# Last expert stage of a four-layer graph network: batched transposed router, assignment inverted on TensorE, rows gathered and results scattered tile by tile

### What is the reference?

```python
def _L1_ffn_ref(x, gate_w, gate_b, W1, b1, W2, b2):
    B, T, D, H, E = (16, 128, 256, 512, 8)
    xf = x.reshape(-1, Dd)
    logits = xf @ gate_w + gate_b
    probs = jax.nn.softmax(logits, axis=-1)
    top2_vals, top2_idx = jax.lax.top_k(probs, 2)
    cw = jnp.zeros((N, Ee)).at[jnp.arange(N)[:, None], top2_idx].add(top2_vals)
    def step(acc, params):
        w1, bb1, w2, bb2, we = params
        h = jax.nn.gelu(xf @ w1 + bb1, approximate=False)
        return (acc + we[:, None] * (h @ w2 + bb2), None)
    out, _ = jax.lax.scan(step, jnp.zeros_like(xf), (W1, b1, W2, b2, cw.T))
...
x = x + _L1_ffn_ref(_layernorm(x, axis=-1)[None], ...)[0]
```

### What was edited?

All of it is in the last stage, except that `prepare` fills 4 MB and not 7 MB of `xd_buf` with zeros (the top-1 layer still needs those).

- **Router**: the 25 tiles go in 7 groups of up to 4 (`QUADS`). All are normalised first, into a buffer that holds all of them; the 8 transposes of a group go to two PSUM banks, ACT copies 512 columns at a time, and the gate's 8 columns are now the weights while 512 nodes stream. The scores come out as 8 rows by 512 columns, DVE adds the bias (`lt`), and one small transpose per tile turns them back into `ps_l`, which is copied once. ACT's queue stores the normalised rows to a new table `xn_tab` in DRAM, one DMA per group.
- **Assignment**: no row is sent. DVE splits each pair's place into partition and tile, makes one-hot matrices of both for 10 pairs of a partition at a time (`hot_p`, 128 wide, and `hot_t`, 56 wide, times a code of node and choice), and TensorE sums 50 products into `ps_found`: the code of the pair at each place. From it come the row to gather (`from_i`) and the row to write (`to_i`; empty places get rows of their own behind the results). The softmax shares are computed after the table of experts.
- **Expert loop**: the same compute steps, as straight code. POOL gathers each tile from `xn_tab` (8 buffers), and scatters each result tile to row 2 x node + choice of `ye_buf` (6 buffers), 12 tiles behind. The table of experts is read into registers once.
- **Collect**: SP waits for all result DMAs, then loads both results of each node in node order, 5 tiles at a time, into the room of the weights; DVE adds as before.

```diff
-        xd_buf = dram("xd_buf", (max(EXP0 * CAPR + NPAD, NTOP2 * P), D))
+        xd_buf = dram("xd_buf", (EXP0 * CAPR + NPAD, D))
         yd_buf = dram("yd_buf", (EXP0 * CAPR, D))
-        ye_buf = dram("ye_buf", (NTOP2 * P, D))
+        xn_tab = dram("xn_tab", (NPAD, D))
...
-            xd_v = K["xd_buf"][0:NTOP2 * P, :].rearrange("(g p k) d -> g p k d", p=P, k=8)
-            for g in range(NTOP2 // 8):
+            xd_v = K["xd_buf"][0:EXP0 * CAPR, :].rearrange("(g p k) d -> g p k d", p=P, k=8)
+            for g in range(EXP0 * CAPR // (8 * P)):
...
+        xn = t("xn", [P, NT, D], F32)
+        xt = t("xt", [P, 2, 2, QUAD * P], F32)
+        lt = t("lt", [EXP1, 2, QUAD * P], F32)
...
+        xin = t("xin", [P, XR, D], F32)
...
+            sp.wait_ge(s_yp, NTOP2)
+            for k in range(YR):
+                sp.wait_ge(s_yst[k], 16 * len(range(k, NTOP2, YR)))
+            for g in range(NB):
+                t0, t1 = g * CT, min(g * CT + CT, NT - 1)
+                sp.dma_start(results(g)[:, 0:t1 - t0, :, :],
+                             y_rows[t0 * P:t1 * P, :, :].rearrange("(t p) k d -> p t k d", p=P)).then_inc(s_got[g], 16)
...
-            def send(s, u, i, _):
-                n = NLAST if isinstance(s, int) and s == NT - 1 else P
-                pool.wait_ge(s_to, 2 * s + 2)
-                pool.nop(nofuse=True)
-                for k in range(2):
-                    pool.indirect_dma_start(K["xd_buf"], bass.IndirectOffsetOnAxis(ap=to_i[0:n, u, k:k + 1], axis=0),
-                                            xn[0:n, u, :], None).then_inc(s_sent[u], 16)
...
+            pool.wait_ge(s_from, 2)
+            pool.wait_ge(s_xnst, 16 * len(QUADS))
+            LAG = XR + 4
+            for s in range(NTOP2 + LAG):
+                if s < NTOP2:
+                    wait(pool, s_xp, s - XR + 1)
+                    pool.indirect_dma_start(xin[:, s % XR, :], None, K["xn_tab"],
+                                            bass.IndirectOffsetOnAxis(ap=from_i[:, s:s + 1], axis=0)
+                                            ).then_inc(s_xin[s % XR], 16)
+                if s >= LAG:
+                    r = s - LAG
+                    pool.wait_ge(s_yc, r + 1)
+                    pool.indirect_dma_start(K["ye_buf"], bass.IndirectOffsetOnAxis(ap=to_i[:, r:r + 1], axis=0),
+                                            yout[:, r % YR, :], None).then_inc(s_yst[r % YR], 16)
...
+            for g, quad in enumerate(QUADS):
+                n = len(quad) * P
+                act.wait_ge(s_xt, g + 1)
+                wait(act, s_lp, g - 1)
+                for k in range(2):
+                    act.activation(xt[:, g % 2, k, 0:n], ps_xn[g % 2][k][:, 0:n], ACT.Copy).then_inc(s_xtc, 1)
+                act.wait_ge(s_xn, quad[-1] + 1)
+                act.dma_start(K["xn_tab"][quad[0] * P:(quad[-1] + 1) * P, :].rearrange("(t p) d -> p t d", p=P),
+                              xn[:, quad[0]:quad[-1] + 1, :]).then_inc(s_xnst, 16)
...
+            for g in range(len(QUADS) + 3):
+                if g < len(QUADS):
+                    quad = QUADS[g]
+                    pe.wait_ge(s_xn, quad[-1] + 1)
+                    wait(pe, s_xtc, 2 * g - 2)
                     for k in range(2):
+                        for j, tile in enumerate(quad):
+                            mm = pe.transpose(ps_xn[g % 2][k][:, j * P:(j + 1) * P], xn[:, tile, k * P:(k + 1) * P],
+                                              ident[:, :])
                     mm.then_inc(s_xt, 1)
+                if 1 <= g <= len(QUADS):
+                    v = g - 1
+                    n = len(QUADS[v]) * P
+                    pe.wait_ge(s_xtc, 2 * v + 2)
+                    wait(pe, s_lt, v - 1)
                     for k in range(2):
+                        mm = pe.matmul(ps_y[v % 2][0:EXP1, 0:n], gate[:, k, :], xt[:, v % 2, k, 0:n],
+                                       start=(k == 0), stop=(k == 1))
+                    mm.then_inc(s_lp, 1)
+                if g >= 3:
+                    v = g - 3
+                    pe.wait_ge(s_lt, v + 1)
+                    for j, tile in enumerate(QUADS[v]):
+                        mm = pe.transpose(ps_l[:, tile * EXP1:(tile + 1) * EXP1], lt[:, v % 2, j * P:(j + 1) * P],
+                                          ident[0:EXP1, 0:EXP1])
+                    mm.then_inc(s_back, 1)
...
+            for g in range(NB):
+                pe.wait_ge(s_onehot, g + 1)
+                for k in range(2 * CT):
+                    mm = pe.matmul(ps_found, hot_p[:, g % 2, k, :], hot_t[:, g % 2, k, :],
+                                   start=(g == 0 and k == 0), stop=(g == NB - 1 and k == 2 * CT - 1))
+                mm.then_inc(s_code, 1)
...
+            for v, quad in enumerate(QUADS):
+                n = len(quad) * P
+                dve.wait_ge(s_lp, v + 1)
+                wait(dve, s_back, v - 1)
+                dve.tensor_scalar(lt[:, v % 2, 0:n], ps_y[v % 2][0:EXP1, 0:n], gate_b[:, :], None, ALU.add
+                                  ).then_inc(s_lt, 1)
...
+            for g in range(NB):
+                wait(dve, s_code, g - 1)
+                o.did(dve.tensor_tensor(hot_p[:, g % 2, :, :], numbers(K["iota_f"], P), spread(part_f, g, P), ALU.is_equal))
+                o.did(dve.tensor_tensor(hot_t[:, g % 2, :, :], numbers(iota_t, NTOP2), spread(tile_f, g, NTOP2),
+                                        ALU.is_equal))
+                o.then()
+                dve.tensor_tensor(hot_t[:, g % 2, :, :], hot_t[:, g % 2, :, :], spread(code, g, NTOP2), ALU.mult
+                                  ).then_inc(s_onehot, 1)
...
+            dve.wait_ge(s_code, NB)
+            dve.tensor_copy(found[:, :], ps_found).then_inc(s_found, 1)
+            dve.wait_ge(s_found, 1)
+            o.did(dve.tensor_scalar(empty[:, :], found[:, :], 0.0, None, ALU.is_equal))
+            o.did(dve.tensor_scalar(from_i[:, :], found[:, :], -1.0, 0.0, ALU.add, ALU.max))
+            o.then()
+            o.did(dve.tensor_tensor(empty[:, :], empty[:, :], dump[:, :], ALU.mult))
+            dve.tensor_scalar(from_i[:, :], from_i[:, :], 1, None, ALU.logical_shift_right).then_inc(s_from, 1)
+            o.then()
+            o.did(dve.scalar_tensor_tensor(out=empty[:, :], in0=found[:, :], scalar=-1.0, in1=empty[:, :],
+                                           op0=ALU.add, op1=ALU.add))
+            o.then()
+            dve.tensor_copy(to_i[:, :], empty[:, :]).then_inc(s_from, 1)
...
+            for s in range(NT):
+                g, j = divmod(s, CT)
+                rows = slice(0, NLAST if s == NT - 1 else P)
+                if j == 0:
+                    dve.wait_ge(s_got[g], 32 if g == NB - 1 else 16)
+                for k, count in enumerate((s_one, s_sum)):
+                    if k:
+                        dve.wait_ge(s_one, s + 1)
+                    dve.scalar_tensor_tensor(out=x[rows, s, :], in0=results(g)[rows, j, k, :],
+                                             scalar=share[rows, s, k:k + 1], in1=x[rows, s, :], op0=ALU.mult, op1=ALU.add
+                                             ).then_inc(count, 1)
```

387 lines of the change are left out of this document (170 added, 217 removed).

### What did one profiled run look like?

The page is one execution under the profiler, slowest core; times in us unless marked ns, Lnnn a source line. Parts: engine busy times, 40 slices in busy tenths (PEclk is TensorE's granted clock), DMA queues, the critical chain, the costliest instruction groups (busy, mean ns, idle before and its releaser), DMA issues. The chain is left out here.

```text
span 3160.9 us, 60071 instructions
## 1 busy us (share of the span) xinstructions
PE 2312.0 (73%) x15090; PEld 1721.7 (54%) x15091; DVE 2183.7 (69%) x8253; ACT 1066.1 (34%) x3566; POOL 1523.6 (48%) x1506
## 2 busy tenths in 40 slices
PE   2786667787754899600879999999999982609990
PEld 0664333333334555400569999999999971506660
DVE  9996677666653211143779999999999989434453
ACT  1000100000000222100458888888888871201110
POOL 0223777777767777776044444444444410060006
PEclk6787776655555899855989999999999985559995
DMA  5401333533451334111333333333333332422214
GB/s 179 146 20 22 90 91 98 146 102 98 102 77 49 106 123 118 34 52 30 114 90 75 72 74 75 75 74 73 75 75 74 73 69 85 146 80 63 63 56 129
DMA packets 272960, 268.21 MB, mean 85 GB/s; under 512 B 147403, under 2 KB 228999, under 8 KB 272289
## 3 DMA queue, kind: packets, MB, share of 16 engines
q0 software_dynamic: 63616, 145.86, 17.7%
q1 hardware_dynamic: 204322, 114.71, 13.0%
q10 hardware_dynamic: 4736, 4.29, 0.4%
HBM read 196.38 MB, written 68.34 MB: 84 GB/s over the span
## 5 line engine op out<-in xcount | busy, mean ns | idle before, releaser
L1639 POOL DMA_INDIRECT l_rows<-xl_tab,l_ra x440 | 463.8, 1054 | 497.6 <-DMA l_ra<-rec_a 393.9
L790 PE MATMUL c_ps<-c_rows,c_hot 128*128 128x256 f32 x864 | 433.9, 612 | 176.3 <-DVE c_hot L917 78.2
L772 POOL DMA_INDIRECT c_rows<-h_tab,c_rec x432 | 454.0, 1051 | 144.4 <-issue 96.3
L1033 POOL DMA_INDIRECT rec_a<-m_stage_r,m_stage_i x390 | 385.9, 990 | 118.9 <-issue 116.5
L790 PEld LDWEIGHTS c_ps<-c_rows,c_hot 128*128 128x128 f32 x864 | 194.9, 277 | 414.8 <-DVE c_hot L917 256.1
L1783 DVE CUSTOM_DVE_ANT_0 l_junk<-l_ps_lb,l_pen 128x256 bf16<-128x256 f32 x880 | 319.4, 420 | 5.9 <-PE l_ps_lb L1745 4.4
L924 DVE TENSOR_TENSOR x_sb<-x_sb,c_ps 128x256 f32 x432 | 181.6, 420 | 190.7 <-PE c_ps L790 177.7
L1702 PE MATMUL l_bank_l<-g_att_d,l_rz 128*128 128x4 f32 x1760 | 238.3, 256 | 4.0 <-ACT l_rz L1689 1.6
L1677 ACT ACTIVATE l_val<-l_rows,l_val 128x64 f32<-128x64 f32 x880 | 234.2, 337 | 7.1
L1667 ACT ACTIVATE g_acc<-g_acc,l_cexp x880 | 234.0, 345 | 1.1 <-issue 0.9
L1702 PEld LDWEIGHTS l_bank_l<-g_att_d,l_rz 128*128 128x128 f32 x1760 | 219.3, 191 | 20.9 <-ACT l_rz L1689 6.1
(11 more groups left out here) (478 smaller groups left out, 5704.4 us busy)
## 6 DMA issues: line engine op xcount, KB each, us to landing
m_w<-in_L_ffn_w SPq DMA_DIRECT2D x16, 1024.0 KB, 9.2
rec_a<-p_blank SPq DMA_DIRECT2D x110, 102.0 KB, 2.4
l_ra<-rec_a SPq DMA_DIRECT2D x220, 51.0 KB, 2.1
e_w<-in_L_ffn_W SPq DMA_DIRECT2D x16, 512.0 KB, 9.7
xd_buf<-attr_mid SPq DMA_DIRECT2D x7, 1024.0 KB, 11.5
e_xin<-xd_buf SPq DMA_DIRECT2D x56, 128.0 KB, 2.1
ye_buf<-e_yout SPq DMA_DIRECT2D x56, 128.0 KB, 1.7
l_rows<-xl_tab,l_ra POOLq DMA_INDIRECT x440, 3.0
```

The source lines that it names most:

```text
L772: pool.indirect_dma_start(rows[:, u, :], None, K["h_tab"], bass.IndirectOffsetOnAxis(ap=rec[:, n % RSLOTS, k, 0:1].bitcast(I32), axis=0)). ...
L790: pe.matmul(ps[s % NB][:, :], hot[:, u, :], rows[:, u, :], start=True, stop=True).then_inc(s_agg, 1)
L1033: pool.indirect_dma_start(K["rec_a"], bass.IndirectOffsetOnAxis(ap=stage_i[:, u, k:k + 1], axis=0), stage_r[:, u, k, :], None).then_inc(s_ ...
L1639: pool.indirect_dma_start(rows[:, u, j, :], None, K["xl_tab"], bass.IndirectOffsetOnAxis(ap=ra[:, u, j, A_SRC:A_SRC + 1].bitcast(I32), axi ...
```

### How fast was the old version?

| | us |
|---|---|
| median of 3 runs (lowest, highest) | 3166.48 (3164.11, 3168.03) |
| the profiled execution | 3162.6 |
| its span, first to last instruction | 3160.9 |
| router, from the first normalised tile to the first reduction of the scores | 50.60 |
| routing, to the last place | 14.87 |
| send, to the first tile copied for the experts | 72.38 |
| expert loop, to the last tile of results | 233.42 |
| collect and output | 76.06 |

### What did the forecast say?

TensorE was taken to bound the router and expert loop, with send and collect only moving rows by index. Gains 26.5 + 1.8 + 46.1 + 0 + 36.1 = 110.5 off 3166.5 gave 3056 us, range 3044 to 3080.

### Faster or slower?

New time over old: 0.9666, so faster.

The changed kernel takes 3059.38 us (median; 3058.41 to 3060.61) where the kernel before took 3166.09 beside it: a ratio of 0.9666, 95% interval 0.9654 to 0.9678, or 106.7 us less. The forecast was 3056, with a range of 3044 to 3080.

The account below looks back on a forecast made before the run.

Parts of the forecast that it names:

- Router: Router stretch: 1.4 + 19.1 + 2.3 + 1.3 = 24.1 us, full clock after 4.5 us at half; gain 26.5.
- the first paragraph: On what bounds the kernel: in the router TensorE, costliest the gate, 357 ns per pass of 8 columns.
- Routing: Stretch after the router, 14.9 us: moving the block of shares on DVE away gains 1.8.
- Assignment: Replaces the send of 72.4 us: 26.3 us in all, gain 46.1.
- the two lengths in the earlier trace rows: `prepare`'s one-hot products: 20 passes take 2.44 us at full clock, 4.53 at half; only the first group taken at half.
- all groups at half clock: Rival in the assignment: clock low throughout the one-hot part, 25.6 us for 18.6, 7.0 more, 3063; chance 0.05.
- The one-hot part: Five one-hot groups in the assignment, first at half clock and then at DVE's pace: 18.6 us.
- Expert loop: Loop of 233.4 us: TensorE's work per tile unchanged at 4.10 us, POOL's DMAs covered; gain 0.
- POOL's 2.54 us: Expert loop: two indirect DMAs per tile at 0.97 busy plus 0.30 of issue each, under a tile's 4.10.
- Collect: Collect and output, 76.1 us before: 40.0 with loads in node order at the weight loads' rate; gain 36.1.
- DVE's tile: Collect: 25 tiles at 1.01 us each on DVE, 25.3 us, with four of the loads running under them.

Follow-up runs that it names:

- narrow: New kernel with the gate multiplied per tile as before, its 8 columns streaming and the bias added in the one copy of the scores: 3068.19 us, ratio 0.9691.
- pool_three: New kernel with each gather of the expert loop issued twice, three indirect DMAs per tile: 3061.00 us, ratio 0.9669.
- pool_four: New kernel with each gather and each scatter of the expert loop issued twice, four indirect DMAs per tile: 3107.99 us, ratio 0.9816.
- warm: New kernel with 8 extra products of 512 columns on TensorE ahead of the one-hot groups: 3059.41 us, ratio 0.9660.
- swap: New kernel with the one-hot products' operands exchanged, 128 columns streaming and not 56, plus a small transpose: 3056.56 us, ratio 0.9653.
- swap_held: swap plus 8 extra products before the one-hot groups and 5 behind them: 3054.24 us, ratio 0.9646.
- all_parts: swap_held plus early table, shares in the wait for results, 8 result loads issued by SP and ACT in turn, finer last stores: 3050.62 us, ratio 0.9635.

### Why was the prediction right, and where it was not?

- **Router**, 24.1 forecast, 23.92 measured. The sum of transposes, wide products and small transposes held, with 3.17 us per group against 3.0, and the clock came up as forecast. ACT and the stores stayed hidden: ACT was busy 7.88 of 23.92 us and its stores took 0.34 to 0.39 to issue. But the reason that the first paragraph gives, a pass of 357 ns for 8 columns, was read from a mean of overlapping durations. The sum didn't use it. By narrow the form of the product, with its clock, is a quarter of this gain, and at full clock the narrow form takes no longer than the wide one; the bias passes, about half of the gain by the estimate above, are not named in that paragraph.
- **Routing**, 13.1 and 13.06: moving the shares away was worth 1.8.
- **Assignment**, 26.3 and 32.79. The step that failed is the choice between the two lengths in the earlier trace rows, 2.44 at full and 4.53 at half clock, with half clock for the first group alone. The rival that names it (all groups at half clock) priced the stretch at 33.3, and it got 0.05 where it should have had the most: the nearest row of the same form, the router of before, was 98% busy at 0.50 with 128 columns of weights per pass. The forecast took the router as evidence for its new router and not for its new one-hot products. Nor did show a run of such products alone: the groups that took 2.44 stood among wide products, and the 4.53 came behind a wait of 3.85 us. The one-hot part, from its first instruction on DVE to the first of decoding, took 24.6 us for 18.6. The other terms of the stretch held: 0.9 for splitting the places, 1.3 for decoding, 6.0 from there to the first tile's copy for 5.7.
- **Expert loop**, 0 forecast, 1.0 gained, at its start and not in a tile: two tiles still start 4.10 us apart, but the clock came up 1.9 us sooner behind the first tile's copy, which no term of the forecast names. POOL's 2.54 us was right, and pool_three and pool_four show how far the cover reaches: 3.80 a tile costs nothing that can be told, 5.1 costs 46.9 us in the stage.
- **Collect**, 40.0 and 38.40. The loads ran at up to 389 GB/s, the rate of the weight loads, so DVE was the bound as forecast, and the first load took 6.15 for 5.7. Mis-sized was DVE's tile: 1.01 us is one pair by itself, with the ends of its two instructions; 25 in a row take 0.92 each.
- **Together** the forecast for the stage was 347.2 (10.3 for the statistics and the five stretches). Add 6.5 for the assignment, take off 1.0 for the loop, 1.6 for the collect and 0.2 for the rest, and 350.9 is there. So the total was close partly by luck: one miss of 6.5 us was nearly half made up by small ones the other way.

### What carries over to other kernels?

Read the pitch of pipelined instructions from consecutive starts or from a run of them, not from the mean duration of one. Ask of each new product on TensorE at which clock the nearest product of the same form ran in the trace, and what ran around it: exchanging the operands of a one-hot sum took 5.4 us off its stretch, extra work ahead of it 2.9, of which 1.5 went again in the loop. And where rows must be gathered or scattered by index, put the issues beside a stage that another engine bounds: 112 of them cost nothing in this loop, and 50 cost over 60 us where nothing else ran.

### What did the runs show of the hardware?

- The clock fell although TensorE went on working: in narrow within the second group of 128-by-8 products, without a pause around it, and in warm at the third group of 128-by-56 ones, behind pauses of 0.34 to 0.39 us. In swap, whose one-hot products stream 128 columns, it rose, and stayed through pauses of 0.44 us. It also stayed at 1.00 in a stretch where TensorE idled 13% (pool_four).
- After a pause with 0.70 us of work in 3.4 it fell to 0.50 and stood there for 3.1 us (swap_held); at the start of the loop it came up between 2.6 and 5.6 us after the first product began (new kernel, warm).
- Eight loads on two queues moved 369 to 392 GB/s together, no more than one queue's 389, and the load of tiles 5 to 9 was there only 12.4 us after the first issue (all_parts).
